# Restaging the head of a gated-recurrence and expert kernel: gate logs, decays and lists of the first eight steps

## The diff under test

It drops the matmuls that summed the logs by head; the chunk's total is now copied out of the exponentiated query rows (`exp_tot` from `e_row`), and the decay to the chunk's end comes from a matmul with a strictly lower triangle (`after`), followed by one exponential. Part 1 of the gates gets scratch and semaphores of its own and is worked out directly beside part 0. The search's tiles and lists, three more decay tiles and two more broadcast rows get places of their own, so the decays of steps 0 to 7 depend on no search and on no earlier step. Odd steps below 8 score into a second bank of PSUM. The first expert's row transposes, the row scaling and the row stores move to other steps, and more search rounds stand behind the fourth product.

```diff
-    BESIDE_JOB = (3, 3, 3, 7, 0)
+    BESIDE_JOB = (3, 2, 2, 9, 0)
+    FREE = 8
+    XN_STORES = {3: 4, 5: 5, 8: 6, 10: 7}
-    SPECIAL = {("gate", 1): None, ("gate", 3): None, ("down", 0): ("top", 0, 0), ("gate", 5): ("x", 0, 0)}
+    SPECIAL = {("gate", 1): None, ("gate", 3): None, ("down", 0): ("top", 0, 0), ("gate", 6): None,
+               ("down", 6): ("x", 0, 0), ("gate", 7): ("x", 0, 1), ("down", 7): ("kt", 0, 2)}
...
+            + [dec_last[:, :, :]] + [attn_raw[:, n, :, :].rearrange("p k (h n) -> p (k h) n", n=P) for n in range(3)]
+        lb_more = [ahead[:, n * HH * P:(n + 1) * HH * P].rearrange("p (h n) -> p h n", h=HH) for n in range(2)]
+        a_more = y_ps[:, 0:2, :].rearrange("p t (h n) -> p (t h) n", n=P)
+        def dec_of(t):
+            return dec[t if t < FREE else (t - 3) % DECS]
+        def lb_of(n):
+            return lb_more[n - 2] if n in (2, 3) else lb_row[n % 2][:, :, :]
+        def a_of(t):
+            return a_more if t < FREE and t % 2 else a_ps[:, :, :]
...
                 store_part(0, 0)
+                store_lb(0)
                 store_part(0, 1)
-                store_lb(0)
                 sp.wait_ge(d_out, 16)
-                sp.wait_ge(chain, CHAIN)
-                for n in range(2):
+                sp.wait_ge(chain[0], CHAIN)
+                for n in range(4):
                     load_lb(n)
+                store_part(0, 2)
                 store_xn(2)
...
                 load_keys(0)
-                store_part(0, 2)
-                store_xn(3)
                 store_part(0, 3)
                 load_rows(0, [0])
+                store_xn(3)
                 load_stacks(0)
                 load_stacks(1)
                 load_rows(0, [1])
+                store_lb(1)
...
# ScalarE
                 def rows(b):
                     act.activation(e_row[:, :, :], e_row[:, :, :], ACT.Exp).then_inc(row_exp, 1)
+                    act.wait_ge(row_exp, b + 1)
+                    act.activation(exp_tot[:, :, b * TPB:(b + 1) * TPB],
+                                   e_row[:, :, :].rearrange("p k (c n) -> p k c n", n=P)[:, :, :, P - 1], ACT.Copy)\
+                       .then_inc(tot_set, 1)
...
                 gates_exp(0)
+                gates_exp(1)
                 evacuate(FIRST[0])
                 gates_ln(0)
+                gates_ln(1)
+                evacuate(FIRST[1])
+                gates_ratio(0)
+                gates_ratio(1)
...
                 decays(0)
+                decays(1)
+                sums(1)
+                for t in range(2, DECS):
+                    decays(t)
                 for u in range(LAST):
...
-                    if u + 1 < TS:
+                    if u < FREE - DECS:
+                        decays(u + DECS)
+                    if FREE - 1 <= u < TS - 1:
                         decays(u + 1)
...
# GpSimd, ahead of the steps
-                gates_left(0)
-                gates_sum(1)
+                low_part(1)
                 low_part(2)
-                gates_rest(1)
+                gates_parts(1)
                 low_part(3)
-                mask(0)
+                gates_log(1)
+                for n in range(FREE // 2):
+                    mask(n)
...
# TensorE
-                    if t >= 1:
-                        pe.wait_ge(a_read, t)
+                    if t == 1:
+                        pe.wait_ge(a_step[1], 6)
+                    if t >= 2:
+                        pe.wait_ge(a_read, t if t >= FREE else t - 1)
...
                 sums(0)
-                totals(0)
-                sums_turned(0)
                 make(FIRST[4])
                 make(FIRST[5])
+                sums(1)
```

More of the change, by code:

```diff
@@ L31 @@
 BW = 2 * KD * P + D
+HALF = 2
 HI, LO = 0, 1
@@ L109, in build @@
         dec_last = sb("dec_last", [P, G4, P])
-        consts = ahead[:, 2 * MI * BW - NT * D - 5 * P:]
+        with ExitStack() as lent:
+            under = sb_in(lent)("under", [P, 2 * KD, HALF, B * CAP // HALF])
+        xgt = sb("xgt", [P, 2, KD, B * CAP], F32R)
+        consts, found, lists = (under[:, n, 1, :] for n in range(3))
         stat = (consts[:, 0:NT], consts[:, NT:2 * NT], consts[:, 2 * NT:4 * NT].rearrange("p (t n) -> p t n", n=2))
-        tri, ones = consts[:, P:2 * P], consts[:, 2 * P:3 * P]
-        head_rows = consts[0:H, 3 * P:5 * P].rearrange("p (k n) -> p k n", k=KD)
+        tri, ones, after = (consts[:, n * P:(n + 1) * P] for n in range(1, 4))
+        aff_t, top_val = found[:, 0:N // 2], found[:, N // 2:N // 2 + CAP]
+        top_at = found[:, N // 2 + CAP:N].bitcast(U32)
+        top_idx, top_rev = lists[:, 0:P], lists[:, P:2 * P]
+        batch_base = lists[:, 2 * P:2 * P + B * E].rearrange("p (b e) -> p b e", b=B)
         delta_row = sb("delta_row", [P, H])
@@ L116, in build @@
         w_in = sems_in(whole)("attn_qk_in", "attn_vo_in", "rows_in")
-        normalise(nc, stage_of(makers), x_tiles, xn_tiles, w_attn, w_logit, delta, norm_w, ident, tri, ones, head_rows,
+        normalise(nc, stage_of(makers), x_tiles, xn_tiles, w_attn, w_logit, delta, norm_w, ident, tri, ones, after,
                   delta_row, logits, x_all, xn_stored, stat, w_in, attn_w, attn_raw, norm_col, arena, fixed)
         mixed(nc, stage_of(makers), x, out, xn_dram, qk_dram, lb_tiles, s_dram, ffn_dram, w_experts, d_out,
-              ident, tri, ones, head_rows, delta_row, logits, qs0, qs1, e_row, xg, small, y_sb, x_all, xn_stored, stat,
-              w_in, attn_raw, norm_col, dec_more, dec_last, aff_t, top_val, top_at,
-              neg_lb, exp_rest, exp_tot, attn_w, wo_r, w_r, hid_r, topk, arena, fixed)
+              ident, tri, ones, after, delta_row, logits, qs0, qs1, e_row, xg, small, y_sb, x_all, xn_stored, stat,
+              w_in, attn_raw, norm_col, dec_more, dec_last, ahead, aff_t, top_val, top_at, top_idx, top_rev, batch_base,
+              neg_lb, exp_rest, exp_tot, attn_w, wo_r, w_r, hid_r, xgt, topk, arena, fixed)
 def q_stacks(arena):
@@ L139, in stage_of, with normalise @@
     return (stack, *(m(stack) for m in makers))
-def normalise(nc, stage, x_tiles, xn_tiles, w_attn, w_logit, delta, norm_w, ident, tri, ones, head_rows, delta_row,
+def normalise(nc, stage, x_tiles, xn_tiles, w_attn, w_logit, delta, norm_w, ident, tri, ones, after, delta_row,
               logits, x_all, xn_stored, stat, w_in, attn_w, attn_raw, norm_col, arena, fixed):
@@ L196, in _ @@
                 pool.memset(ones[:, :], 1.0).then_inc(consts, 1)
-                pool.memset(head_rows[:, :, :], 1.0).then_inc(consts, 1)
+                pool.memset(after[:, :], 1.0).then_inc(consts, 1)
                 pool.wait_ge(consts, 4)
@@ L202, in _ @@
                                    base=0, pattern=[[1, P]], channel_multiplier=-1).then_inc(consts, 1)
[L203 to L209, removed]
+                pool.affine_select(out=after[:, :], in_=after[:, :], compare_op=ALU.is_ge, fill=0.0,
+                                   base=-1, pattern=[[-1, P]], channel_multiplier=1).then_inc(consts, 1)
                 pool.memset(block_mask[:, :, :, :], 1.0).then_inc(setup, 1)
@@ L381, in _ @@
             def _(pe):
-                pe.wait_ge(consts, 8)
+                pe.wait_ge(consts, 7)
                 def turn(i):
@@ L443, in mixed @@
 def mixed(nc, stage, x, out, xn_dram, qk_dram, lb_tiles, s_dram, ffn_dram, w_experts, d_out, ident, tri, ones,
-          head_rows, delta_row, logits, qs0, qs1, e_row, xg, small, y_sb, x_all, xn_stored, stat,
-          attn_in, attn_raw, norm_col, dec_more, dec_last, aff_t, top_val, top_at, neg_lb, exp_rest, exp_tot,
-          attn_w, wo_r, w_r, hid_r, topk, arena, fixed):
+          after, delta_row, logits, qs0, qs1, e_row, xg, small, y_sb, x_all, xn_stored, stat,
+          attn_in, attn_raw, norm_col, dec_more, dec_last, ahead, aff_t, top_val, top_at, top_idx, top_rev, batch_base, neg_lb, exp_rest, exp_tot,
+          attn_w, wo_r, w_r, hid_r, xgt, topk, arena, fixed):
     stack, sb, ps, sem, pair = stage
@@ L553, in mixed @@
                  + [dec[n][:, 0, :] for n in range(2)],
-                 [y_sb[:, 0:2, :].rearrange("p t d -> p (t d)")[:, 0:384], th[:, 0:384],
-                  y_sb[:, 2:4, :].rearrange("p t d -> p (t d)")[:, 0:384], small[:, 512:896]]]
-        spare[1] = [spare[1][n] for n in (0, 1, 2, 2, 3, 1)]
+                 [ahead[:, 2 * HH * P + n * 3 * P:2 * HH * P + (n + 1) * 3 * P] for n in (0, 1, 2, 3, 4, 2)]]
         z, en, u_sum, ln_u, c1, ru = ([by_tile(spare[p][n]) for p in range(2)] for n in range(6))
-        lf, tot = c1, en
+        lf = c1
         lb = by_tile(sg[:, :])
@@ L574, in mixed @@
         aff_ps, lb_ps = up_ps[0], by_tile(up_ps[1][:, :])
-        tot_ps, lbt_ps = (y_ps[:, 2 * n:2 * n + 2, :].rearrange("p t d -> p (t d)") for n in range(2))
-        tot_ps, lbt_ps = by_tile(tot_ps), lbt_ps.rearrange("p (g n) -> p g n", n=P)
-        head_ps = up_ps[0]
+        rest_ps, lbt_ps = (y_ps[:, 2 * n:2 * n + 2, :].rearrange("p t d -> p (t d)") for n in range(2))
```

(161 more changed lines are left out.)

92 lines of the change are left out of this document (25 added, 67 removed).

## The computation

```python
xn = layernorm(x)
# branch 1: recurrence with a forget gate, 16 heads of 16, chunks of 128 rows
q, k, v = silu(xn @ Wq.T), silu(xn @ Wk.T), xn @ Wv.T
lf = cumsum(log_sigmoid(xn @ Wf.T + delta))            # within a chunk, by head
A = (q @ k.T) * exp(where(mask, lb_i - lb_j, -inf))    # decays
o = A @ v + (q * exp(lb)) @ S
S = exp(tot) * S + (k * exp(tot - lb)).T @ v           # tot = lb of the chunk's last row
s = rmsnorm(o) * norm_weight @ Wo.T
# branch 2: eight experts, each takes its best 128 rows of every batch
affinity = softmax(xn @ gate_w.T)
gating, idx = top_k(affinity.T, 128)
h = silu(xn[idx] @ w_gate.T) * (xn[idx] @ w_up.T)
out[idx] += gating * (h @ w_down.T)
result = x + s * silu(out)
```

## The kernel as it stood

| | |
|---|---|
| median of three runs | 858.71 us |
| profiled execution, its time | 857.91 us |
| its span in the profile | 856.0 us |
| TensorE busy | 788.5 us (92%) |
| VectorE busy | 549.4 us (64%) |
| ScalarE busy | 502.4 us (59%) |
| GpSimd busy | 412.6 us (48%) |

### One profiled run, no edit

How to read it: one execution, slowest core, us unless ns; L and a number is a source line. 1 busy time by engine, 2 the same in 40 slices (tenths; PEclk the granted TensorE clock), 3 DMA queues, 4 the chain that set the end, 5 groups by cost and what they waited for, 6 DMA issues and landing times.

```text
span 856.0 us, 17481 instructions
## 1 busy us (share of the span) xinstructions
PE 788.5 (92%) x6484; PEld 681.0 (80%) x6484; DVE 549.4 (64%) x1031; ACT 502.4 (59%) x1150; POOL 412.6 (48%) x361
## 2 busy tenths in 40 slices
PE   7716999999999999999999999999999999999950
PEld 5514788888888888888888888888888888888840
DVE  6786566666656766666666676666567666556567
ACT  5676665666566655666566655665466555654431
POOL 7564643556254715563265625472455435470221
PEclk9767899999999999999999999999999999999985
DMA  8368997777566766686577757676566667562939
GB/s 273 115 219 257 257 372 204 151 185 200 166 137 192 153 208 158 172 201 194 151 150 193 179 178 159 164 181 208 157 165 196 179 168 219 174 133 93 281 92 284
DMA packets 137605, 160.85 MB, mean 188 GB/s; under 512 B 11824, under 2 KB 108592, under 8 KB 137520
## 3 DMA queue, kind: packets, MB, share of 16 engines
q1 hardware_dynamic: 124800, 142.91, 55.6%
q0 software_dynamic: 12288, 16.79, 12.1%
q10 hardware_dynamic: 432, 0.04, 0.0%
HBM read 117.48 MB, written 42.21 MB: 187 GB/s over the span
## 4 chain that ended last, share of the span: by engine, by line
PE 85%; DVE 6%; SPq 1%; ACT 1%; POOL 1%; issue 1%; DMA 1%; DVEq 0%; POOLq 0%; ACTq 0%
PE y_ps L1523 21%; PE g_ps L1495 20%; PE up_ps L1495 20%; PE m_ps L1387 5%; PE a_ps L1447 4%; PE o_ps L1483 3%; PE m_ps L1431 3%; PE m_ps L1405 2%; PE m_ps L1424 2%; PE o_ps L1472 1%; PE m_ps L1415 1%; DVE e_row L1270 1%; PE m_ps L1397 1%; DMA lb_row<-lb_tiles 1%; PE o_ps L1455 1%
## 5 line engine op out<-in xcount | busy, mean ns | idle before, releaser
L1495 PE MATMUL up_ps<-xgt,w_r 128*128 128x512 f32 x768 | 206.3, 404 | 0.0
L1523 PE MATMUL y_ps<-w_r,hid_r 128*128 128x256 f32 x1536 | 204.8, 283 | 0.7 <-DVE hid_r L1351 0.7
L1495 PE MATMUL g_ps<-xgt,w_r 128*128 128x512 f32 x768 | 200.2, 396 | 0.5 <-DVE sg L1335 0.5
L1335 DVE SCALAR_TENSOR_TENSOR sg<-sg,g_ps 128x512 f32<-128x512 f32 x128 | 87.7, 685 | 168.7 <-ACT sg L1106 161.8
L1523 PEld LDWEIGHTS y_ps<-w_r,hid_r 128*128 128x128 f32 x1536 | 192.7, 190 | 1.7 <-DVE hid_r L1351 0.9
L811 POOL TENSOR_TENSOR w_r<-w_raw,w_r 128x768 fp32r<-128x768 f32 x64 | 123.7, 1934 | 104.1 <-ACT w_r L1016 103.8
L1495 PEld LDWEIGHTS up_ps<-xgt,w_r 128*128 128x128 f32 x768 | 139.2, 189 | 28.1
L1495 PEld LDWEIGHTS g_ps<-xgt,w_r 128*128 128x128 f32 x768 | 136.6, 190 | 23.3 <-DVE sg L1335 0.7
L1106 ACT ACTIVATE sg<-g_ps 128x512 f32<-128x512 f32 x128 | 76.4, 597 | 121.0 <-PE g_ps L1495 111.8
L837 POOL DMA_INDIRECT ffn_dram<-y_sb,idx_all x64 | 105.1, 1642 | 75.1 <-DVE y_sb L1257 59.3
L806 POOL TENSOR_SCALAR_AFFINE_SELECT lb_row<-lb_row 128x1024 f32<-128x1024 f32 x64 | 78.1, 1229 | 85.2 <-DMA lb_row<-lb_tiles 85.1
(11 more groups left out here) (246 smaller groups left out, 1009.3 us busy)
## 6 DMA issues: line engine op xcount, KB each, us to landing
lb_row<-lb_tiles SPq DMA_DIRECT2D x64, 512.0 KB
w_raw<-w_experts SPq DMA_DIRECT2D x64, 384.0 KB
qk_dram<-qk_r SPq DMA_DIRECT2D x32, 512.0 KB, 4.5
k_st<-qk_dram SPq DMA_DIRECT2D x96, 128.0 KB
arena<-qk_dram SPq DMA_DIRECT2D x192, 64.0 KB
x_all<-x SPq DMA_DIRECT2D x8, 512.0 KB, 9.6
xn_dram<-x_all SPq DMA_DIRECT2D x8, 512.0 KB, 5.9
e_row<-lb_tiles SPq DMA_DIRECT2D x64, 64.0 KB
```

What stands on the lines that cost most here:

```text
L1335: dve.scalar_tensor_tensor(out=sg[:, :], in0=sg[:, :], scalar=1.0, in1=g_ps[:, :], op0=ALU.add, op1=ALU.mult).then_inc(t_done, 1)
L1495: mm = pe.matmul(bank[:, :], w_r[:, m, a, at:at + P], xgt[:, b, k, half * 512:(half + 1) * 512], start=(j == 0 and k == 0), stop=(j == len ...
L1523: mm = pe.matmul(y_ps[:, j, :], hid_r[p][:, a, j * P:(j + 1) * P], w_r[:, m, b, DOWN:DOWN + D], start=(m == 0 and q == 0 and j % 2 == 0), ...
```

## Timing with the edit

The edit hardly moved the run time (-0.47%).

| | before | after |
|---|---|---|
| median, 8 runs each | 858.77 us | 854.85 us (852.88 to 857.11) |
| ratio to before, 95% interval | | 0.9953 (0.9937 to 0.9969) |
| profiled execution, its span | 856.0 us | 852.7 us |
| start of the first expert matmul (timeline) | 86.41 us | 82.80 us |
| start of the last expert gate product | 818.71 us | 815.80 us |

The kernel is 3.9 us faster, where 6.5 were forecast. The first expert matmul comes 3.6 us earlier and the last gate product 2.9 us, of the 3.3 us between the two profiled spans, so nearly the whole gain is made in the head. The lead is 4.65 us at the sixth gate product (121.47 before, 116.82 after) and 3.5 at the seventh (127.35 and 123.85).

A forecast was written before the change was run, and what follows sets the result against it. The head was taken to bound: 61.33 us plus 15 to 16 of VectorE work (77) plus 3 for hand-overs put the first expert matmul at 80, 6.5 us earlier. Predicted 852.2 us, 8 in 10 between 847.5 and 857.0.

The forecast's parts named there:

- the head bounds, and its gain stays: TensorE is full from about 90 us to the tail, so the change acts only before that, where expert steps wait for attention.
- the earlier sums: The change takes the second sums, totals and exponentials out of steps 0 to 6; no size of its own was given.
- the ready decays: The change lets the decays of eight steps be ready before the scores; no size of its own was given.
- a second bank: In the head, it lets two scores be in flight; no size of its own was given.
- the first scores would come earlier: They had waited 6.61 us, until 62.83, for stacks that follow from the queries' last low part; that wait was called loose.
- the last low part of the queries: It ran on GpSimd only at 53.70 us, behind the second gates; the change brings it forward by some 6 us.
- search and four copies: On VectorE, ending at 57.38 and 61.33 us; scores stand behind them, so the change can't move them much below that.
- The forecast's sum: 15 to 16 us of VectorE work after 61.33 gives 77; 3 us for hand-overs puts the first expert matmul at 80.
- four broadcasts could hold back the stacks: A way to end slower, with late row stores and weights starving first expert steps: about 862 us; chance of slower 0.07.
- VectorE's work: Left after 61.33: eight scores (5.5 us), the merge (2), other pieces (about 8), 15 to 16 us if it never waits.
- a gather landing at 72 us: About 5 us of issue on GpSimd behind the merge; it lands near 72 and allows about the same first expert matmul.
- steps 8 to 15 would not lose all of it: These later steps keep part of the 6.5 us lead, though transfers there come closer together.

## Looking back

### Why the prediction was right in direction and too large in size

- **That the head bounds, and its gain stays: right.** TensorE is full behind the head (from 90 to 150 us after the change it worked 10.00 of each 10 us, but for one stretch with 9.12). The first expert matmul moved from 86.41 to 82.80 us (3.6), the last gate product from 818.71 to 815.80 (2.9), and the kernel took 854.85 us for 858.77 (ratio 0.9953, 0.9937 to 0.9969). The forecast was 852.2, with the first expert matmul at 80.
- **What made the gain: named, but not singled out.** The prediction listed the earlier sums, the ready decays and a second bank side by side. The main cause is the rows and decays that are ready ahead of the scores. With only two broadcast rows, loaded when a tile comes free, and all else of the change kept, the kernel took 860.45 us, against 859.16 for the kernel before in that session (ratio 1.0016, 1.0001 to 1.0031), and the first expert matmul stood at 87.33. Between the fourth and the fifth score the third row then took 6.56 us to load; ScalarE waited 14.34 us for it and its mask, until 74.43, and the work behind those decays in its program followed only at 76.8. With the second part's sums put back among the scores instead, the first expert matmul slipped by 0.7 us and the last gate product by 0.8, while the whole took 2.2 us more (857.07 us, ratio 0.9978, 0.9965 to 0.9991); so that part is worth less than the rows, and its size is open between 0.8 and about 2 us. The second bank was not tried by itself, but it was in place in the kernel with two rows, which gained nothing.
- **That the first scores would come earlier because the last low part of the queries does: wrong.** The part came 6.7 us earlier, as said (46.97 for 53.70). VectorE, whose search and four copies were to hold the scores until 61.33, was done at 58.81. But the first score started at 63.95 and not before 62.83, since TensorE waited for the stacks (8.58 us). The store of that part took 7.18 us to land, with the DMA engines 1.02 busy from 50 to 60 us, where the kernel before had them 0.54 busy. By the Trainium skill ("DMA: Bandwidth & Descriptors", section "Queues, rings and completion order") each DMA engine takes a ring's descriptors in ring order, so what is issued later starts behind what is queued. The trace agrees: with the loads of the third and fourth broadcast rows (1 MB) moved behind the last two query stores, the store was issued at 48.16 for 51.35 and landed at 55.55 for 58.53, and the stacks, now behind the rows, took 6.22 us for 3.04. That kernel took 856.99 us (ratio 0.9977), no better. The forecast's sum has no term for the fuller queue; that four broadcasts could hold back the stacks was named only as a way to end slower, at about 862 us. They did hold them back, and the kernel was still faster.
- **That VectorE's work and a gather landing at 72 us set the end: wrong.** VectorE was busy 4.23 and 5.31 of the 10 us from 60 and from 70. Two other chains ended together at 78 to 79 us. One is the gather: issued from 67.2 to 72.2, it landed at 79.0, 7.7 us behind its last issue, with DMA 1.01 busy from 70 to 80. The other is the scores: ScalarE waited 6.14 us for the first query rows, until 70.57, the fifth score came at 74.15, and TensorE's last work ahead of the gathered rows ended at 78.16, so that it waited only 0.95 us for them. Taking away either wait alone gave nothing: with the merge of the search's lists, which the gather needs, ahead of the first score the kernel took 855.51 us (0.9951), with ScalarE's exponential of the query rows one step later 855.21 us (0.9948). With both, the first expert matmul came at 77.63 and the kernel took 852.44 us (0.9917, 0.9890 to 0.9944; four runs). So by the medians these two waits held most of the missing 2.6 us; as its interval overlaps a little with that of the change, and the granted clock rose as well (1.00 for 0.50 from 70 to 75 us), the size stays open.
- **That steps 8 to 15 would not lose all of it: right.** The lead was 4.65 us at the sixth gate product and 3.5 at the seventh; between them VectorE waited 2.78 us for ScalarE's high part of the next batch's queries, and ScalarE 2.41 us for an earlier store to DRAM.

### What to carry to other kernels

When a prefetch is made deeper, add up the bytes of the stretch that it moves into: a store that feeds a later load pays for what is queued ahead of it (here it landed 3.0 us earlier with 1 MB less ahead). An engine that runs its program in order passes one late transfer on to all that stands behind it (here 14.34 us of ScalarE), so place the instruction that waits behind those that others need. If taking away the longest wait gives nothing, look for a second one that ends at the same time, and take both away before you call either harmless.

### What the runs showed that was not expected

- The four copies behind the search took 0.97, 0.94, 0.93 and 1.06 us before, and 0.22 to 0.23 us after. Before, GpSimd ran tensor operations from 57.0 to 62.3 us, beside all four; after, it was idle from 55.7 to 67.2. The kernel with the two row loads behind the query stores shows both in one trace: its first two copies, from 58.00 to 58.47 us with GpSimd idle, took 0.22 and 0.23 us, and the last two, from 58.48 on beside GpSimd's mask and product (58.47 to 60.79), 1.16 and 1.23. So these copies are slow beside GpSimd's tensor operations. The 3 us were no gain, since VectorE then waited 5.53 us for the first score.
- The granted clock was 0.50 (1.2 GHz) from 50 to 80 us after the change, while before it was 0.64 and 0.66 on average in the two stretches from 60 to 80, where TensorE ran 132 matmuls for 89 after. What this took from the gain was not measured; the kernel with the merge earlier and the query rows later had 1.00 from 70 to 75 us.
- The row scaling that moved to GpSimd took 5.82 us for four tiles in the change, and 4.85 us in the kernel with the merge earlier and the query rows later, where it became the next limit; on VectorE four tiles had taken 1.73 and 2.22 us before.
